# Moving a kernel's layer-norm steps to other slots, and its inverse square roots from ScalarE to GpSimd

**Trace summary.** How to read it: one execution, slowest core, us unless ns; L and a number is a source line. 1 busy time by engine, 2 the same in 40 slices (tenths; PEclk the granted TensorE clock), 3 DMA queues, 4 the chain that set the end, 5 groups by cost and what they waited for, 6 DMA issues and landing times. The chain is left out here.

```text
span 951.7 us, 15590 instructions
## 1 busy us (share of the span) xinstructions
PE 871.3 (92%) x4684; PEld 561.0 (59%) x4684; DVE 776.5 (82%) x2384; ACT 756.5 (79%) x1875; POOL 132.5 (14%) x114
## 2 busy tenths in 40 slices
PE   5777999999999999999999999999999999979782
PEld 4654656656575666656575666657565666636341
DVE  6666676888889898888989898888989888786945
ACT  4145798888889888888889898888888888889961
POOL 4101010111112021111102011111102011111111
PEclk9977899999999999999999999999999999999997
DMA  5359435273655636274655627265554626264001
GB/s 157 52 70 124 68 59 81 45 99 67 79 90 83 97 51 102 41 105 75 79 90 76 102 44 104 45 95 85 79 90 68 103 44 99 36 83 75 8 17 44
DMA packets 49188, 71.59 MB, mean 75 GB/s; under 512 B 5329, under 2 KB 23761, under 8 KB 49105
## 3 DMA queue, kind: packets, MB, share of 16 engines
q1 hardware_dynamic: 49104, 70.60, 48.3%
HBM read 11.27 MB, written 8.39 MB: 21 GB/s over the span
## 5 line engine op out<-in xcount | busy, mean ns | idle before, releaser
L597 ACT ACTIVATE neg_s<-neg_s,neg_max 128x512 f32<-128x512 f32 x512 | 369.7, 724 | 83.9 <-DVE neg_max L781 82.1
L781 DVE CUSTOM_DVE_ANT_0 neg_s<-ps,negmask 128x512 f32<-128x512 f32 x512 | 332.7, 685 | 60.0 <-issue 33.1
L589 ACT ACTIVATE pt<-ps 128x512 f32<-128x512 f32 x512 | 275.2, 593 | 19.7 <-PE ps L476 19.7
L476 PE MATMUL ps<-q_stack,k_stack 98*128 98x512 f32 x512 | 269.1, 583 | 9.1 <-DMA q_stack<-c_rows 9.0
L472 PE MATMUL ps<-negmask_t,ident_b 128*128 128x512 bf16 x512 | 200.1, 391 | 10.3 <-ACT pt L589 10.3
L452 PE MATMUL ps<-k_stack,q_stack 96*128 96x512 f32 x512 | 178.2, 419 | 22.8 <-DVE c_rows L771 10.8
L452 PEld LDWEIGHTS ps<-k_stack,q_stack 96*128 96x128 f32 x512 | 99.0, 194 | 63.4 <-DVE neg_max L781 18.5
L472 PEld LDWEIGHTS ps<-negmask_t,ident_b 128*128 128x128 bf16 x512 | 49.5, 97 | 126.9 <-issue 71.8
L489 PE MATMUL ps<-pt,v 128*32 128x512 f32 x1024 | 123.8, 601 | 0.0
L476 PEld LDWEIGHTS ps<-q_stack,k_stack 98*128 98x128 f32 x512 | 102.9, 201 | 13.1 <-issue 12.6
L597 ACT ACTIVATION_READ_ACCUMULATOR neg_s<-neg_s,neg_max 128x1 f32 x512 | 101.1, 197 | 0.0
(11 more groups left out here) (96 smaller groups left out, 1418.6 us busy)
## 6 DMA issues: line engine op xcount, KB each, us to landing
q_stack<-stage_hi SPq DMA_DIRECT2D x64, 256.0 KB, 5.4
k_stack<-stage_hi SPq DMA_DIRECT2D x64, 256.0 KB, 7.7
q_stack<-stage_lo SPq DMA_DIRECT2D x32, 256.0 KB, 5.6
k_stack<-stage_lo SPq DMA_DIRECT2D x32, 256.0 KB, 9.9
out<-o SPq DMA_DIRECT2D x16, 512.0 KB, 6.0
x_raw<-in_x SPq DMA_DIRECT2D x31, 256.0 KB, 3.7
pt<-in_adj SPq DMA_DIRECT2D x2, 512.0 KB, 4.4
q_stack<-c_rows SPq DMA_DIRECT2D x64, 8.0 KB, 2.7
```

The source lines that it names most:

```text
L476: nc.tensor.matmul(ps[:, bank, :], k_stack[parity(b)][0:KC, h, m * P:(m + 1) * P], q_stack[parity(b)][0:KC, h, :], start=False, stop=True) ...
L589: nc.scalar.activation(pt[:, (b * UNITS + u) % PT_RING, n, :], ps[:, st_bank(u, n)[0], :], ACT.Exp).then_inc(p_exp, 1)
L597: nc.scalar.activation(neg_s[:, (b * TILES + k) % MS_RING, :], neg_s[:, (b * TILES + k) % MS_RING, :], ACT.Exp, bias=neg_max[:, parity(b), ...
L781: nc.vector.tensor_tensor_reduce(out=neg_s[:, (b * TILES + k) % MS_RING, :], in0=ps[:, SA + (k if k < 4 else k + 1 if k < 20 else k + 2) % ...
```

**Starting point.**

| what | value |
| --- | --- |
| time, median of 3 runs | 953.97 us (951.26 to 954.11) |
| profiled execution, its own time | 953.49 us |
| profiled execution, span | 951.7 us |
| granted TensorE clock, mean | 0.969 of full speed |
| TensorE matmul busy | 871.3 us (92%) |
| VectorE busy | 776.5 us (82%) |
| ScalarE busy | 756.5 us (79%) |
| GpSimd busy | 132.5 us (14%), 114 instructions |
| GpSimd add, 128x512 f32 | 1.29 us each (x32, `yb<-yb,o`) |

**Reference program.**

```python
deg = adj.sum(axis=1)
deg_inv_sqrt = jnp.where(deg > 0, jax.lax.rsqrt(deg), 0.0)
norm_adj = adj * deg_inv_sqrt[:, None] * deg_inv_sqrt[None, :]
g = einsum('nm,bmo->bno', norm_adj, einsum('bni,io->bno', x, w_gcn)) + b_gcn
x = layernorm(x + g)                                   # norm 1
q, k, v = heads(x @ w_qkv)                             # 8 heads of 32
attn = softmax(where(adj == 0, -inf, q @ k.T * scale))
o = concat(attn @ v) @ w_proj + b_proj
ln = (o - mean(o)) * rsqrt(var(o) + 1e-5) * gamma + beta   # norm 2
x = layernorm(x + o + ln)                              # norm 3
```

**Change tried.** The three norms' inverse roots, and the one of the degrees, become one GpSimd instruction each, `var_eps ** -0.5`, with a tensor of exponents. ScalarE's square root and its logarithm-exponential pairs go, and so does VectorE's reciprocal of the degree root; the table with logarithm and exponential is asked for before ScalarE's first copies. VectorE's Newton steps stay. VectorE's split of x leaves slots 1, 3, 5 and 6 for slots 13 and 15 (a step earlier) and 3 and 4; the two halves of `ln2_add` go from slots 8 and 9 to 7 and 10, `ln3_finish` from 13 to 12. The mask is made a step later, in slot 9. GpSimd's own adds move, and one load of x is issued ahead of the rows of c.

```diff
@@ sync, step
+                load_x(minus(i, -3), 0)
                 load_c(i, 0)
-                load_x(minus(i, -3), 0)
@@ scalar
-            at_hi_part(0)
-            at_hi_part(1)
-            act.wait_ge(deg_step, 4)
-            nc.scalar.activation(deg_root[:, :], deg[:, :], ACT.Sqrt).then_inc(root_made, 1)
-            at_hi_part(2)
-            at_hi_part(3)
             nc.scalar.preload_act_table_set("natural_log_exp_and_others")
+            for m in range(T):
+                at_hi_part(m)
...
-                    act.wait_ge(step_sem, upto(steps, b, k))
-                    nc.scalar.activation(root[n][:, :], var_eps[n][:, :], ACT.Ln).then_inc(root_sem, 1)
-                    act.wait_ge(root_sem, upto(per, b, at + 1))
-                    nc.scalar.activation(root[n][:, :], root[n][:, :], ACT.Exp, scale=-0.5).then_inc(root_sem, 1)
...
-                    if s == 1:
-                        inverse_root(front, 0)
-                    if s == 7:
-                        inverse_root(back, 1)
-                    if s == 12:
-                        inverse_root(back, 2)
@@ vector
             def split_x(b, t):
                 if live(b):
                     if t == 0:
-                        wait(dve, gcn_sum, upto(2, b, 0))
+                        wait(dve, z_sum, upto(C, b, 0))
...
-                    if s in (8, 9):
-                        ln2_add(back, s - 8)
+                    if s in (7, 10):
+                        ln2_add(back, s // 10)
                     if s == 11:
                         ln3_stats(back)
-                    if s == 13:
+                    if s == 12:
                         ln3_finish(back)
-                    if s in (1, 3, 5, 6) and not (first_step(i) and s < 5):
-                        split_x(minus(i, -2), (1, 3, 5, 6).index(s))
+                    if s in (3, 4):
+                        split_x(minus(i, -2), s - 1)
+                    if s in (13, 15):
+                        split_x(minus(i, -3), s // 15)
                     if s == 6 and first_step(i):
                         make_mask_t()
-                    if s == 12 and first_step(i):
+                    if s == 9 and filling(i):
                         make_masks()
@@ gpsimd
+            nc.gpsimd.memset(exponent[:, :], -0.5).then_inc(exponent_made, 1)
+            pool.wait_ge(exponent_made, 1)
+            pool.wait_ge(deg_step, 4)
+            nc.gpsimd.tensor_tensor(deg_root[:, :], deg[:, :], exponent[:, :], ALU.pow).then_inc(root_made, 1)
+
+            def inverse_root(b, n):
+
+                if live(b):
+                    chain, done, steps, k = ((ln1_step, ln1_root, LN1_STEPS, 9), (ln2_step, ln2_root, LN2_STEPS, 9),
+                                             (ln2_step, ln2_root, LN2_STEPS, 29))[n]
+                    pool.wait_ge(chain, upto(steps, b, k))
+                    nc.gpsimd.tensor_tensor(root[n][:, :], var_eps[n][:, :], exponent[:, :], ALU.pow).then_inc(done, 1)
+
...
-                    if s in (1, 6) and not first_step(i):
-                        add_bias(first, s // 6)
+                    if s == 1:
+                        inverse_root(front, 0)
+                    if s == 3 and not first_step(i):
+                        add_bias(first, 1)
                     if s in (4, 5):
-                        add_o(minus(i, 2), s - 4)
-                    if s in (10, 12):
-                        add_beta(i, s // 2 - 5)
+                        add_o(back, s - 4)
+                    if s == 7:
+                        inverse_root(back, 1)
+                    if s in (8, 10):
+                        add_beta(i, s // 2 - 4)
+                    if s == 12:
+                        inverse_root(back, 2)
+                    if s == 15:
+                        add_bias(minus(i, -3), 0)
```

More of the change, by code:

```diff
@@ L133, in gcn_attention_resnorm_kernel @@
         wg_raw, wp_raw = yb_flat[:, 0:C, :], yb_flat[:, C:2 * C, :]
+        exponent = sb("exponent", [P, T])
         d_inv = sb("d_inv", [P, T])
@@ L148, in gcn_attention_resnorm_kernel @@
         ident_made, ones_made, deg_step, root_made = (sem(n) for n in ("ident_made", "ones_made", "deg_step", "root_made"))
+        exponent_made = sem("exponent_made")
         adj_t_made, at_hi_set, at_set, consts_made = (
@@ L687, in _ @@
             dve.wait_ge(root_made, 1)
[L688 to L691, removed]
+            deg_link(nc.vector.tensor_tensor(d_inv[:, :], deg_root[:, :], deg_root[:, :], ALU.mult))
+            deg_link(nc.vector.scalar_tensor_tensor(d_inv[:, :], d_inv[:, :], -0.5, deg[:, :], ALU.mult, ALU.mult))
+            deg_link(nc.vector.scalar_tensor_tensor(d_inv[:, :], d_inv[:, :], 1.5, deg_root[:, :], ALU.add, ALU.mult))
             deg_link(nc.vector.tensor_tensor(d_inv[:, :], d_inv[:, :], deg_pos[:, :], ALU.mult))
@@ L819, in ln1_finish @@
                 if live(b):
-                    newton(0, ln1_step, LN1_STEPS, b, 9, ln1_root, upto(2, b, 2))
+                    newton(0, ln1_step, LN1_STEPS, b, 9, ln1_root, upto(1, b, 1))
                     for t in range(T):
@@ L834, in ln2_rstd @@
                 if live(b):
-                    newton(1, ln2_step, LN2_STEPS, b, 9, ln2_root, upto(4, b, 2))
+                    newton(1, ln2_step, LN2_STEPS, b, 9, ln2_root, upto(2, b, 1))
             def ln2_add(b, h):
@@ L858, in ln3_finish @@
                 if live(b):
-                    newton(2, ln2_step, LN2_STEPS, b, 29, ln2_root, upto(4, b, 4))
+                    newton(2, ln2_step, LN2_STEPS, b, 29, ln2_root, upto(2, b, 2))
                     for t in range(T):
@@ L946, in _ @@
             nc.gpsimd.memset(ones[:, :], 1.0).then_inc(ones_made, 1)
+            pool.wait_ge(ones_made, 1)
+            nc.gpsimd.memset(exponent[:, :], -0.5).then_inc(exponent_made, 1)
[8 more added lines that the diff above has]
+                    nc.gpsimd.tensor_tensor(root[n][:, :], var_eps[n][:, :], exponent[:, :], ALU.pow).then_inc(done, 1)
             split_weight(0)
@@ L973, in step @@
             def step(i):
-                first = minus(i, -2)
+                first, front, back = minus(i, -2), minus(i, -1), minus(i, 2)
                 for s in range(SLOTS):
-                    if s in (1, 6) and not first_step(i):
-                        add_bias(first, s // 6)
+                    if s == 1:
+                        inverse_root(front, 0)
+                    if s == 3 and not first_step(i):
+                        add_bias(first, 1)
                     if s in (4, 5):
-                        add_o(minus(i, 2), s - 4)
-                    if s in (10, 12):
-                        add_beta(i, s // 2 - 5)
+                        add_o(back, s - 4)
[7 more added lines that the diff above has]
+                        add_bias(minus(i, -3), 0)
             run(pool, step)
```

**After the run.** New time over old: 1.0336, so slower.

The changed kernel took 985.45 us (median of 6 runs, 983.1 to 988.79) against 953.81 us of the kernel before: 1.0336 times as long, 95% interval 1.0309 to 1.0363. It was forecast faster, at 942 us.

What follows compares the result with a forecast made beforehand. It took no engine as full by itself: TensorE, busy 53.0 of 55 us, is held up in turn by VectorE and ScalarE. Gains of 9 + 1.5 + 1, about 11 us, gave 942 us, 930 to 957 at 8 in 10.

Steps and rivals of the forecast that it cites:

- VectorE's work is only rearranged, for 0 to 6 us gained: VectorE's slots: 8 and 9 get lighter, 7, 10 and 12 heavier; 0 to 6 us gained, 1 taken.
- ScalarE's 48 pairs hold it for 19 us, and about half is gained: ScalarE, three root pairs a step of 0.39 us each: 48 pairs are 19 us, 9 us counted as gained.
- 1.5 us gained at the start: Start: two table loads of 1.28 us leave ScalarE, one on the way to the degree root; about 1.5 us gained.
- At the end the roots gain nothing: Last chain: a GpSimd root may take as long as ScalarE's pair did; nothing gained.
- The power costs well under 1 us: GpSimd: its 512-column add takes 1.29 us, so four columns of a power should cost well under 1 us.
- The rival, a power of 3 us with VectorE standing at its Newton steps: Slots 7 and 12: VectorE stands about 1 us each, 2 us a step, ending near 975 us; slower given 0.16.

**Why the prediction was wrong.**

The main cause: the split of x was moved to slots that ask for x before the DMA queue, in its order, can bring it, and the load that was moved with it stands ahead of the rows of c. Three runs show it. On the kernel before, the split, its bias adds and the load's place moved alone cost 28.1 us (980.49 against 952.37 us). In the changed kernel, putting those back took away 25.7 us (985.45 to 959.76 us). And in the changed kernel with the loads of x issued earlier, no engine's instruction moved, the whole loss went (985.45 to 951.77 us; 952.37 us before).

It works in three ways. The first is the filling: the loads of x were issued behind loads of stacks, which wait for results of VectorE, and VectorE waited 7.0 and 7.6 us for x; TensorE stood 10.5 us behind the second, and the fourth step began 14.5 us late. The other two are in the steady steps. GpSimd's bias add waits for the load, and VectorE's split meets it or the add behind it: the first instruction of the split took 0.65 to 1.43 us in place of 0.35 in all eleven steps, the second 1.37 us in place of 0.48 in four of them. And with a load of x put ahead of the rows of c, TensorE waited 6.3 us for these in ten places, against 2.7 us before and 0.2 us with the loads early. With both a step took 55.1 us, with the loads early 53.3 us, before the change 53.9 us.

What each of the two costs in a step was not measured apart. With one bias add moved out of the way, TensorE's transposes behind the split waited 3.7 us in place of 15.5, as before the change, but the step fell by 0.4 us only, to 54.7; there the add met another tile of the split (0.96 us), and the wait for the rows of c stayed (6.2 us). With the path of x put back a split met an add in every step as well (0.78 us), and the step took 53.9 us. So the larger part goes with the order of the queue. That the rows of c make all of this part is not shown.

The Trainium skill, "GPSIMD Engine Reference", section "Specifications", says that GpSimd shares its SBUF interfaces with VectorE, in contention with VectorE instructions in a 2-port mode or with two SBUF inputs. The trace agrees for the split's second instruction, which has two SBUF inputs (0.48 to 1.37 us). The first, with one, was slowed too (0.35 to 1.15 us in the step shown); by that rule it ran in a 2-port mode, which no run here shows.

Point by point:

- VectorE's work is only rearranged, for 0 to 6 us gained: this is the step that failed. It counted how full each slot of VectorE is, and never asked whether the input of the moved work is there by then. The queue's order and the line that moved a load in it were in the diff; their price was 25.7 us by the run that put back the split, its bias adds and the load, and 33.7 us by the run that only reordered the queue. Slots 8 and 9, where the rows of c are made, were to get lighter; but TensorE's wait for these rows rose from 9.0 to 19.0 us over the whole span, and was 9.1 us with the loads early.
- ScalarE's 48 pairs hold it for 19 us, and about half is gained: mis-sized. With the roots alone on GpSimd the eleven steady steps took 592.0 us in place of 593.0. TensorE's wait for ScalarE's exponentials fell from 50.5 to 46.4 us there, but ScalarE's wait for VectorE's maxima rose from 82.1 to 90.3 us. So ScalarE's pairs were hardly what the step waited for.
- 1.5 us gained at the start: the degree root came sooner (with the roots alone on GpSimd VectorE's first split began at 9.58 us, 10.88 before), but VectorE's first mask began at 55.8 us, 55.3 before, and the fourth step at 216.4 us, 217.0 before. At most 0.6 us of it was left there.
- At the end the roots gain nothing: they lose there. VectorE waited 1.12 to 1.13 us for each of the last four, three of which took 0.51 us on ScalarE and one 1.06; together that is 1.9 us. With the roots alone the rest behind the eleven steps grew by 2.8 us and the time by 3.7 us.
- The power costs well under 1 us: it took 1.02 us. Within the steps that was hidden, and VectorE waited for a root in five places only, 5.6 us.
- The rival, a power of 3 us with VectorE standing at its Newton steps, named a time of 975 us, nearer to the measured one, but by a cause that isn't there.

With the loads early the step is 0.6 us shorter than before (53.3 against 53.9 us), 6.2 us in eleven steps, and the rest behind them is 6.7 us longer: the gain in the steady stretch is given back as the pipeline drains. By the profiled executions, 2.8 us of the 6.7 come with the roots alone, and 3.9 us go when the norms are put back to their slots in the changed kernel (144.5 us, in place of 148.4). Which of the moves makes the steps shorter wasn't tried apart; with the roots on GpSimd and the norms in their new slots, but the path of x as before, they took 53.9 us. The later slot of the mask wasn't tried apart either; it stands in the run with the loads early, which lost nothing.

**What to carry to other kernels.**

When work moves to another slot, follow its input back to the DMA that brings it: where that stands in its queue, what the entries ahead wait for, what stands behind it, and whether the load has landed by the new slot, in the filling steps too. Two engines released by the same load will run close together, and if both work on SBUF, one can hold up the other; whether that lengthens a step is to be measured, and here it was the smaller part. Work taken off an engine that waits for another gained little in the steady stretch here (1.0 us), and a longer latency showed at the end, where nothing hides it.

**What the runs showed of the hardware.**

- Four columns of a power on 128 partitions took GpSimd 1.02 us (1.007 to 1.023 in 48 of them). An add of 512 columns took it 1.29 us, so a price by the column taken from the add, from which the forecast argued, did not hold for the power of four columns. On ScalarE the logarithm and the exponential held the engine for 0.39 us together.
- VectorE's two SBUF-only instructions of 256 columns took 1.15 and 1.37 us beside a GpSimd add in place of 0.35 and 0.48 us, and the GpSimd adds kept their 1.29 and 1.30 us: in this overlap VectorE paid alone.
- In the eleven steady steps of the kernel after, each slowed instruction of the split had started after the GpSimd add that it met (by 0.01 to 0.80 us), and ended 0.15 to 0.17 us (one SBUF input) or 0.28 to 0.30 us (two) after the end of that add, however long they had overlapped. So the later VectorE came, the less it lost: as if it stood until the add was over.
